# A fused cross-attention and feed-forward kernel: the second phase's first three steps rearranged

### What does this kernel compute?

```python
x = x + channel_attention(layernorm(x), ctx)   # masks, conv: two coefficients per batch and channel
x = x + 2 * sum_h score_h * B_h @ (A_h @ n)     # n = layernorm(x); score = 8 * softmax(n @ Wr.T + br); 8 heads, rank 16
a = layernorm(x) @ ctx.T                        # per batch, 256 x 256
x = x + softmax(a) @ ctx
n = layernorm(x)
x = x + n @ W_base.T + b_base + low_rank(n)     # low_rank: router softmax, the best 2 of 8 experts, rank 16
```

### What does the change do?

It splits the wait on a norm's transposed halves: products with the high halves start once those have landed, and those with the low halves follow. It moves tile 1's nl norm ahead of step 0, tile 2's into step 0 and tile 3's into step 1, moves tile 0's nf norm into step 1, and moves tile 0's F projection and its left base product from step 3 into step 2, between the transpose of l_low and scores. In the ramp scores and the transposition of the exponentials come before the rise of L, gates come after exp_l and low_hi_l on ScalarE, and VectorE's order follows. Gates from tile 5 on use turned_ps (before: from tile 6).

```diff
--- before.py
+++ after.py
@@ -1001,8 +1001,11 @@
         since(sp, (self.lo_ready, t + 1), used)
         sp.dma_start_transpose(self.lo[s][:, :, :], self.lo_rows[:, :]).then_inc(self.lo_turned, 16)
 
-    def await_parts(self, pe, t):
-        since(pe, (self.hi_turned, 16 * t + 16), (self.lo_turned, 16 * t + 16))
+    def await_hi(self, pe, t):
+        pe.wait_ge(self.hi_turned, 16 * t + 16)
+
+    def await_lo(self, pe, t):
+        pe.wait_ge(self.lo_turned, 16 * t + 16)
 
     def pairs(self, s, hi, lo, chunks=range(DC)):
 
@@ -1018,7 +1021,7 @@
 
 def gate_area(t, first, later):
 
-    return first if t < 2 * RAMP else later
+    return first if t < 5 else later
 
 
 def upto(v):
@@ -1122,18 +1125,17 @@
                 if n < 2:
                     load_ctx(2 + n)
                 load_x(n + 4)
-                if n == 2:
+                if n == 1:
                     nf.turn_hi(sp, 0, 0, (f_full, 0))
                     nf.turn_lo(sp, 0, 0, (f_full, 0))
-                nl.turn_hi(sp, n + 1, 0, (l_projected, n + 1))
-                nl.turn_lo(sp, n + 1, 0, (l_projected, n + 1))
                 if n == 2:
                     load_ctx(4)
-                if n == 2:
                     turn_keys(1)
                 nq.turn_hi(sp, n, 0, (q_scored, n))
                 if n < 2:
                     nq.turn_lo(sp, n, 0, (q_scored, n))
+                    nl.turn_hi(sp, n + 2, 0, (l_projected, n + 2))
+                    nl.turn_lo(sp, n + 2, 0, (l_projected, n + 2))
 
             def step(g, s, n):
                 if there(n - 1):
@@ -1159,8 +1161,9 @@
             for t in range(4):
                 load_x(t)
             turn_keys(0)
-            nl.turn_hi(sp, 0, 0, (l_projected, 0))
-            nl.turn_lo(sp, 0, 0, (l_projected, 0))
+            for t in range(2):
+                nl.turn_hi(sp, t, 0, (l_projected, t))
+                nl.turn_lo(sp, t, 0, (l_projected, t))
             steps(ramp, step)
             sp.wait_ge(f_stored, 16 * NT)
 
@@ -1177,14 +1180,16 @@
                 pool.tensor_tensor(r, r, bias_bc[:, :], ALU.add).then_inc(f_biased, 1)
 
             def ramp(n):
+                if n == 1:
+                    nf.pool_rstd(pool, 0)
                 if n == 2:
                     bias(0)
                 nq.pool_rstd(pool, n)
-                nl.pool_rstd(pool, n + 2)
                 if n == 1:
-                    nf.pool_rstd(pool, 0)
                     value_lo(2)
                     value_lo(3)
+                if n < 2:
+                    nl.pool_rstd(pool, n + 3)
 
             def step(g, s, n):
                 if there(n - 2):
@@ -1202,17 +1207,20 @@
 
             value_lo(0)
             value_lo(1)
-            nl.pool_rstd(pool, 0)
-            nl.pool_rstd(pool, 1)
+            for t in range(3):
+                nl.pool_rstd(pool, t)
             steps(ramp, step)
 
         @block.tensor
         def _(pe):
             def project(nx, s, i, small, free, done, t):
 
-                nx.await_parts(pe, t)
+                nx.await_hi(pe, t)
                 since(pe, free)
-                product(pe, small[:, 0:WA], nx.pairs(s, lambda c: down_hi[i][:, c, :], lambda c: down_lo[i][:, c, :])
+                product(pe, small[:, 0:WA], [(nx.hi[s][:, c, :], w[i][:, c, :]) for c in range(DC) for w in (down_hi, down_lo)],
+                        True, False)
+                nx.await_lo(pe, t)
+                product(pe, small[:, 0:WA], [(nx.lo[s][:, c, :], down_hi[i][:, c, :]) for c in range(DC)], False
                         ).then_inc(done, 1)
 
             def rise(i, acc, cols, low_hi, low_lo, first):
@@ -1237,9 +1245,12 @@
                 last.then_inc(q_turned, 1)
 
             def scores(m):
-                nq.await_parts(pe, m)
+                nq.await_hi(pe, m)
                 since(pe, (k_turned, 64 * (m // 2) + 64), (q_lo, m))
-                product(pe, q_small[:, 0:C], nq.pairs(0, lambda c: k_hi[:, c, :], lambda c: k_lo[:, c, :])).then_inc(q_scored, 1)
+                product(pe, q_small[:, 0:C], [(nq.hi[0][:, c, :], k[:, c, :]) for c in range(DC) for k in (k_hi, k_lo)],
+                        True, False)
+                nq.await_lo(pe, m)
+                product(pe, q_small[:, 0:C], [(nq.lo[0][:, c, :], k_hi[:, c, :]) for c in range(DC)], False).then_inc(q_scored, 1)
 
             def values(m, n, L):
                 vh, vl = v_hi[m // 2 % 2], v_lo[m // 2 % 2]
@@ -1258,29 +1269,34 @@
                 m = n - 1
                 left, right = slice(0, HALF), slice(HALF, D)
                 project(nl, 0, 0, l_small, (l_lo, n), l_projected, n)
-                turn_gate(n + 3, (x_added, n + 3))
+                if n < 2:
+                    turn_gate(n + 3, (x_added, n + 3))
                 pe.wait_ge(l_scaled, n + 1)
                 pe.transpose(l_small[:, 256:256 + P], l_low[:, :], ident[:, :]).then_inc(l_turned, 1)
+                if n == 2:
+                    pe.wait_ge(x_added, 5)
+                    project(nf, 0, 1, f_small, (f_lo, 0), f_projected, 0)
+                    base(0, F0, left, range(DC))
+                    turn_gate(5, (x_added, 5), (nl.lo_ready, 4))
+                if m >= 0:
+                    scores(m)
+                    turn_exp(m)
                 since(pe, (l_lo, n + 1), (q_added, 2 * (n - 2) + 1))
                 rise(0, L0, left, l_low_hi, l_low_lo, True).then_inc(l_full, 1)
                 since(pe, (q_added, 2 * (n - 2) + 2))
                 rise(0, L1, right, l_low_hi, l_low_lo, True).then_inc(l_full, 1)
                 if m >= 0:
-                    scores(m)
-                    turn_exp(m)
                     values(m, n, True)
 
             def step(g, s, n):
                 m, k, fs = n - 1, n - 3, (s + 1) % 2
                 L, Q, F = there(n), there(m), there(k)
                 left, right = slice(0, HALF), slice(HALF, D)
-                if F:
-                    if k == 0:
-                        pe.wait_ge(x_added, 2 * RAMP)
+                if F and k > 0:
                     project(nf, fs, 1, f_small, (f_lo, k), f_projected, k)
                 if L:
                     project(nl, 0, 0, l_small, (l_lo, n), l_projected, n)
-                if F:
+                if F and k > 0:
                     since(pe, (f_added, 2 * k))
                     base(fs, F0, left, range(DC))
                 if there(n + 3):
@@ -1351,22 +1367,22 @@
             def ramp(n):
                 m = n - 1
                 exp_l(n)
-                if n == 0:
-                    nl.scalar_norm(act, 1, (nl.lo_ready, 1))
-                elif n == 1:
-                    nl.scalar_norm(act, 2, (nq.lo_ready, 1))
-                else:
-                    nf.scalar_norm(act, 0, (nq.lo_ready, 2))
-                    nl.scalar_norm(act, 3, (nf.lo_ready, 1))
                 low_hi_l(n)
-                gates(n + 4, (n + 4) // 2, n % 2)
                 if m >= 0:
                     exp_q(m)
                     exp_hi(m)
-                nq.scalar_norm(act, n, (nl.lo_ready, n + 2))
-                if n == 1:
+                gates(n + 4, (n + 4) // 2, n % 2)
+                if n == 0:
+                    nq.scalar_norm(act, 0, (nl.lo_ready, 2))
+                    nl.scalar_norm(act, 2, (nq.lo_ready, 1))
+                elif n == 1:
                     value_hi(2)
                     value_hi(3)
+                    nf.scalar_norm(act, 0, (nl.lo_ready, 3))
+                    nq.scalar_norm(act, 1, (nf.lo_ready, 1))
+                    nl.scalar_norm(act, 3, (nq.lo_ready, 2))
+                else:
+                    nq.scalar_norm(act, 2, (x_added, 6), (nl.lo_ready, 4))
 
             def step(g, s, n):
                 m, k, fs = n - 1, n - 3, (s + 1) % 2
@@ -1404,6 +1420,7 @@
             act.activation(warm[:, :], env["ones"][:, 0:1], ACT.Exp)
             nl.scalar_norm(act, 0)
             gates(3, 1, 1)
+            nl.scalar_norm(act, 1, (nl.lo_ready, 1))
             steps(ramp, step)
 
         @block.vector
@@ -1506,30 +1523,49 @@
                 for half, acc in ((0, Q0), (1, Q1)):
                     add(m, half, acc, q_inv[:, :], q_full, q_added)
 
-            def ramp(n):
-                m = n - 1
-                gates(n, n - 3, True, False)
-                if n == 2:
-                    nf.vector_lo(dve, 0)
-                nl.vector_lo(dve, n + 1)
-                low_part(l_small[:, 256:256 + P], l_low_hi, l_low_lo, l_hi, l_lo, n)
+            def add_low(n):
                 for half, acc in ((0, L0), (1, L1)):
                     add(n, half, acc, 1.0 / WS, l_full, l_added)
-                nq.vector_stats(dve, n, (l_added, 2 * n + 2))
-                if m >= 0:
-                    max_q(m)
-                multiply(n + 3)
-                if m >= 0:
-                    dve.wait_ge(q_exp, m + 1)
-                    dve.reciprocal(q_inv[:, :], q_tot[:, :]).then_inc(q_inverse, 1)
```

(46 more changed lines are left out.)

### What did one profiled run look like?

How to read it: one execution, slowest core, us unless ns; L and a number is a source line. 1 busy time by engine, 2 the same in 40 slices (tenths; PEclk the granted TensorE clock), 3 DMA queues, 4 the chain that set the end, 5 groups by cost and what they waited for, 6 DMA issues and landing times.

```text
span 673.6 us, 10406 instructions
## 1 busy us (share of the span) xinstructions
PE 498.8 (74%) x3202; PEld 340.4 (51%) x3202; DVE 494.9 (73%) x1556; ACT 410.4 (61%) x1026; POOL 219.5 (33%) x273
## 2 busy tenths in 40 slices
PE   4363675656337033553899999999999999999996
PEld 4263574556237032432565656565566556655542
DVE  2867979998899946565878778777887787665441
ACT  4999989998986178455455465547554734333210
POOL 1202624462375633015152233322522433322220
PEclk9656656675565555767999999999999999999999
DMA  8235263302117858356858749768598586583411
GB/s 295 118 124 104 76 137 126 107 20 63 60 35 173 196 106 218 91 126 141 126 157 171 187 99 205 163 158 162 130 194 176 128 157 142 112 155 77 80 43 51
DMA packets 182482, 87.36 MB, mean 130 GB/s; under 512 B 170752, under 2 KB 170752, under 8 KB 182416
## 3 DMA queue, kind: packets, MB, share of 16 engines
q1 hardware_dynamic: 182272, 86.09, 54.7%
q10 hardware_dynamic: 144, 0.52, 0.2%
HBM read 40.45 MB, written 8.39 MB: 72 GB/s over the span
## 4 chain that ended last, share of the span: by engine, by line
PE 49%; DVE 9%; ACT 2%; issue 1%; DMA 0%; POOL 0%; DVEq 0%; ACTq 0%
PE pair_ps L939 32%; PE bank L939 10%; PE l_small L939 3%; PE q_small L939 3%; DVE resid L1497 2%; DVE turned_ps L1492 2%; PE turned_ps L1230 1%; DVE resid L1415 1%; DVE nl_lr L994 1%; PE q_small L1236 1%; PE pair_ps L1230 1%; DVE pair_ps L1492 1%; ACT nl_hr L989 1%; ACT turned_ps L986 1%; DVE nl_st L968 0%
## 5 line engine op out<-in xcount | busy, mean ns | idle before, releaser
L312 ACT ACTIVATE compared<-keys,lower 128x256 bf16<-128x256 f32 x256 | 125.9, 494 | 13.3 <-DVE lower L674 9.4
L939 PE MATMUL pair_ps<-base_hi,nf_hi 128*128 128x512 f16 x256 | 97.1, 379 | 2.6 <-DVE resid L1415 2.6
L939 PE MATMUL pair_ps<-base_lo,nf_hi 128*128 128x512 f16 x256 | 97.0, 379 | 0.0
L939 PE MATMUL pair_ps<-base_hi,nf_lo 128*128 128x512 f16 x256 | 97.0, 379 | 0.0
L524 PE MATMUL sums_ps<-ones,xn 128*128 128x1 f32 x256 | 55.7, 352 | 36.4 <-DVEq L812 25.4
L524 PEld LDWEIGHTS sums_ps<-ones,xn 128*128 128x128 f32 x256 | 55.2, 332 | 37.2 <-issue 26.2
L1177 POOL TENSOR_TENSOR resid<-resid,bias_bc 128x1024 f32<-128x1024 f32 x16 | 37.7, 2354 | 61.8 <-ACT nf_hr L989 61.8
L1331 ACT ACTIVATE gate<-mask,coef,dcoef 128x128 f32<-128x128 uint8 x128 | 50.6, 481 | 0.8 <-PEq L108 0.8
L976 POOL TENSOR_SCALAR nf_ve<-nf_mv 128x1 f32<-128x1 f32 x16 | 3.6, 227 | 136.6 <-DVE nf_mv L971 136.6
L312 ACT ACTIVATION_READ_ACCUMULATOR compared<-keys,lower 128x1 f32 x256 | 48.0, 187 | 0.0
L530 PE MATMUL sums_ps<-n_good,ones 128*128 128x1 f32 x16 | 4.7, 362 | 55.0 <-DVE steps_down L727 34.2
(11 more groups left out here) (262 smaller groups left out, 1548.1 us busy)
## 6 DMA issues: line engine op xcount, KB each, us to landing
x_in<-in_x_dram SPq DMA_DIRECT2D x16, 512.0 KB, 4.3
x_in<-in_ctx_dram SPq DMA_DIRECT2D x16, 512.0 KB, 4.4
resid<-in_x_dram SPq DMA_DIRECT2D x16, 512.0 KB, 4.3
out_dram<-resid SPq DMA_DIRECT2D x16, 512.0 KB, 3.2
c_in<-in_ctx_dram SPq DMA_DIRECT2D x15, 512.0 KB, 6.3
keys<-in_L_ffn_W_base_dram SPq DMA_DIRECT2D x8, 512.0 KB, 4.2
c_in<-in_ctx_dram ACTq DMA_DIRECT2D x1, 512.0 KB, 4.8
cruc<-in_L_ffn_A_dram SPq DMA_DIRECT2D x1, 512.0 KB, 8.9
```

The costliest lines, as they stand in the source:

```text
L312: last = act.activation(compared[b % 2][:, u, :], keys[b % 3][:, u, :], ACT.Sign, bias=lower[b % 3][:, u:u + 1], accum_out=signs[b % 3][:, ...
L939: last = pe.matmul(acc, w, m, start=(first and n == 0), stop=(final and n == len(pairs) - 1))
```

### What were the times without the change?

| what | us |
|---|---|
| median of 3 runs | 673.95 |
| the profiled execution's own time | 675.43 |
| its span in the trace | 673.6 |
| TensorE busy | 498.8 (74%) |
| VectorE busy | 494.9 (73%) |
| ScalarE busy | 410.4 (61%) |
| first product of step 0 starts at | 269.82 |
| first product of step 3 starts at | 328.03 |
| last product of step 3 ends at | 350.74 |
| 330 to 350 us: TensorE and VectorE busy | 19.94 and 16.14 of 20.00 |
| 303 to 330 us: TensorE busy, mean granted clock | 14.66 of 27.00, 0.81 |
| one norm on ScalarE, its two passes | 1.21 and 1.23 |
| l_exp in step 2 on ScalarE starts at | 307.93 |
| TensorE's longest wait from 256 to 375 us, for l_low_lo before the bank products | 7.3 |

### What happened to the run time?

The kernel now needs 1.4% more time.

The changed kernel took 684.05 us, the median of 4 runs (680.47 to 684.4), where the kernel before took 673.45 (672.05 to 675.2) beside it. The ratio is 1.0144, with a 95% interval of 1.0102 to 1.0186: slower by about 10 us (9.7 by the ratio, 10.6 as a plain difference of the medians).

What follows compares the result with a forecast made beforehand. The prediction took a serial chain through VectorE, ScalarE and the norms' one PSUM area to bound the ramp, and TensorE from step 3 on. It summed 673.95 + 8.4 - 1.4 = 681 us, 80% range 674.5 to 687.

Steps and rivals of the forecast that it cites:

- The new order is longer behind tile 0's nf_lr: Steps 1 and 2: norms precede step 2's exponential on ScalarE, moving it from 307.93 to about 314.5 us, l_low to 315.6.
- The products don't fill TensorE's idle time: Step 2: tile 0's feed-forward products may run only behind l_low's transpose, taking about 9 us at the 0.50 clock.
- Tile 0's nf_lr ends near 308.3, 4.5 us earlier: Ramp: tile 0's nf_lr, which started at 311.50 us before, comes about 4.5 us earlier and ends near 308.3.
- Tile 2's nq_lr starts 8.4 us later, near 337.6: After step 2's scores, softmax and rise: tile 2's nq_lr starts near 337.6 us instead of 329.20, 8.4 later.
- What step 3 loses of TensorE's work shortens it by 1 us: Step 3: losing 6.6 us of TensorE gains only 1 us, since VectorE's chain from nq_lr to f_low_lo sets its first half.
- The sum: Whole kernel: 673.95 + 8.4 - 1.4 = 681 us; slower by over 0.3% was given 0.80.
- 0.4 of overlap: No place named: a little overlap possibly missed, taken off together with step 3's 1 us as 1.4 us.
- the first projection's 2 us: First projection: the change starts it about 2 us sooner.
- The way to the other side: Step 2's exponential and base product fit TensorE's idle 7.3 us, step 3 shortens: 667 us; faster by over 0.3% given 0.13.

### Why the change was slower, and where the forecast missed its size

The change made the kernel 10.6 us slower (684.05 against 673.45 us; 9.7 by the ratio of 1.0144), and the main cause is one serial chain at the end of the ramp. In the names below nf, nq and nl are the norms of the feed-forward, the attention and the low-rank layer, _lr marks the low halves of a norm's rows (VectorE), l_low and f_low are low-rank products, and the rise brings such a product back to full width. Tile 0's feed-forward projection and left base product, 48 products, were put on TensorE between the transpose of step 2's l_low and scores. That l_low had itself become 8 us later (it starts at 317.22, before at 308.82), since ScalarE makes the norms of tiles 0 (feed-forward), 1 (attention) and 3 (low-rank) before it takes step 2's exponential, which started at 316.35 us in place of 307.93. TensorE stood still for 13.4 us, then ran the 48 products for 8.63 us, and only then scores. With the products alone put back into step 3 the kernel took 676.45 us; with the router's work alone put ahead of the norms 676.11; with both 673.72, level with the kernel before. By the ratios to the kernel before these give back 6.4, 6.9 and 9.2 us. Each alone recovers most of it, because either opens the same chain.

- **The new order is longer behind tile 0's nf_lr.** I forecast the exponential of step 2 at 314.5 us and l_low at 315.6, behind two norms of 3.6 and 2.4 us. The trace has 316.35 and 317.22. The mechanism held, and the kernel with the router ahead of the norms shows it.
- **The products don't fill TensorE's idle time, and take about 9 us.** They took 8.63 us and lay on the chain whole: 5.18 + 1.42 = 6.60 at full clock, the rest from the half-rate start (granted clock 0.50 after the idle stretch, that is 1.2 GHz of 2.4).
- **Tile 0's nf_lr ends near 308.3, 4.5 us earlier.** It ended at 310.2, 2.5 earlier than before. This term was sized wrongly. Counted from the phase's first norm, the maximum of step 1's scores came 6.0 us sooner than before (30.5 against 36.5 us), but tile 0's nf statistics behind the values only 2.7 (41.3 against 44.0): the values waited 2.8 us for the additions that now stand behind gate 4 on VectorE, and then ran in 4.30 us, much of it at the low clock.
- **Tile 2's nq_lr starts 8.4 us later, near 337.6.** It started at 339.18, 10.0 later: the 8.4 and the 2 lost in the point above, less small gains. The forecast's sum from the statistics at 332.5 comes out with 2.4 us for ScalarE's two passes (332.5 + 1.5 + 1.2 + 2.4 = 337.6) and not with the 3.6 that it names, which includes nq_lr itself. The trace took 339.18 - 333.82 = 5.4 us for this piece, and the forecast in effect 5.1.
- **What step 3 loses of TensorE's work shortens it by 1 us.** This step failed in its sign: f_low_lo came 9.8 us later, and the rise behind it 11.0. Without the feed-forward products TensorE idled 7.3 us for tile 4's nl_lr, the granted clock fell to 0.50, gate 6 then took 1.94 us in place of 0.89, and scores, 3.70 us, no longer fitted beneath VectorE's work: they ended at 351.03, and f_low_lo had started at 349.47. From the start of nq_lr to the rise it took 351.03 - 339.18 = 11.9 us, where the kernel before took 10.8 and I forecast 9.8. With the products back in step 3, gate 6 is transposed beneath VectorE's statistics, at full clock, and that stretch takes 343.11 - 333.30 = 9.8. The Trainium skill tells of such a thing in "TensorE: Matmul & The Clock Gate", section "HAM oscillation — how this bites in real kernels": there waits for DMA between bursts of matmuls make the next burst start cold. The trace agrees for a wait on VectorE and ScalarE, with 1.94 against 0.89 us for the same 8 transposes.
- **The sum: 8.4 us on the chain, 1 back in step 3, 0.4 of overlap, 681 us.** To the end of step 3 that is 7.4 us, and the trace has 10.7; behind step 3 it is 0.4 back, and the trace has 2.1. This last term the forecast had only as an unnamed overlap: the kernel before stopped TensorE three times there (1.5 us together), for low halves whose transposition is issued last on the queue as far as the times show, and the split of the waits, done alone on the kernel before, took the stops away and made it 3.4 us faster (669.77 against 673.14 us). Of the split, the forecast counted only the first projection's 2 us, and that started 1.6 us sooner. The time, 684.05, lay in the range of 674.5 to 687, 3 above the forecast. That it came so near is in part luck: 3.3 us too little up to the end of step 3 and 1.7 too little given back behind it work against each other. By the ratios the change holds a gain of 3.2 us, the split's, and a loss of about 13.
- **The way to the other side** (the products lie in idle time, 667 us) came true for the products in the kernel with the router ahead of the norms: its products ran from 309.70 to 318.01 in time that had been idle. It still took 676.11 us, since step 3 then idles 7.3 us instead. Filling the first hole only moved it.

What is left of the rearrangement with neither of these? With both edits, and gate 5 turned in its old area at the head of step 2, the kernel took 670.70 us, 0.22% below the kernel before, measured beside it (ratio 0.9978, 0.9968 to 0.9988); the split alone had 0.9952 (0.9939 to 0.9966). So gate 5, moved into the area that the norms share, held scores up for another 2 us, and what is then left of the new order still costs 0.26% over the split alone. Why it does is open; that the low-rank norms of tiles 1 to 3, made early, hold up the other two in the area that all share is a rival that no run tried alone. Putting the rise ahead of scores was tried for it and made it worse (673.54 us): VectorE's work then stood ahead of the softmax, and the values behind it ran at the low clock for longer.

The Trainium skill, in "Perfetto Trace Analysis", section "Optimization Strategy", advises to find the gaps of the most contended engine and what blocks it there. The trace agrees: the 13.4 us wait names l_low, and what l_low waited for leads one engine further, to ScalarE's order, where behind tile 0's norm two more, from 310.29 to 316.35 us, stood ahead of an exponential of 0.28 us.

### What carries over to other kernels?

Before moving work into another engine's idle time, ask what the instruction in front of it in program order waits for: in-order work placed behind that wait doesn't fill the hole, it comes on top of it, and here products of 6.6 us at full clock cost 7.6 by the medians and 6.0 in the traces up to the end of step 3. Then look at the place that the work left: if other waits there were hidden beneath it, they surface, and the clock may fall with them. Try the parts of a bundled change alone; here a plain split of a wait was worth 3.4 us and was buried under a loss of about 13.

### What did the runs show of the hardware?

The same 12 matmuls of step 1's values, in the same order and behind the same wait of 2.84 us, took 2.76 us in three kernels (products back in step 3; both edits; both edits with gate 5 in its old area) and 4.30 to 4.35 in three others (the changed one, the router early, and the rise first). The granted clock from 296 to 300 us was 1.00 with gate 5 in its old area and 0.70 with the rise first. The 24 matmuls of scores ahead of them went the other way: they took 5.13 us in the three kernels with fast values and 3.91 to 4.01 in the other three. The first line of each pair is scores, the second the values, with gate 5 in its old area and then with the rise first.

```profile
285.65 5.13 PE q_small L939 x24
...
296.46 2.76 PE bank L939 x12
```

```profile
285.50 4.01 PE q_small L939 x24
...
295.19 4.35 PE bank L939 x12
```

So where the clock rises decides which piece pays, and little of it is left in the sum. Counted from the phase's first norm, tile 0's nf statistics, right behind the values, start at 41.0 us with fast values and at 41.3 with slow ones (39.6 and 40.0 in the last two kernels, whose step 0 ran faster). A single piece that is 1.5 us faster in one trace is therefore no gain by itself; a mark further on, counted from a common start, tells more.

Eight f32 transposes on TensorE took 0.89 us at a granted clock of 1.00 (324 to 328 us of the changed kernel) and 1.94 at 0.50 (344 to 348): they follow the clock as the matmuls do.
